# Language-model tower with a mixture of experts: rows split into 16-bit halves by token and turned by DMA

## The chip, the cores and the metric

One core of a Trainium2 chip runs the whole program. The metric is the device time of one execution in microseconds (us), lower being better. TensorE does the matrix products and the transposes, VectorE and ScalarE the elementwise work, GpSimd (POOL) elementwise work and all indirect transfers, SyncE (SP) issues most plain transfers.

## The reference, cut to what matters

```python
def tower(x, ...):                      # x: 64 sequences of 128 token ids
    h = emb[x] + pos                    # 8192 tokens, 256 features, float32
    for l in range(2):                  # attention layer, then MLP 256 -> 1024 -> 256
        h = layer_norm(h + attn(h) @ wo[l]); h = layer_norm(h + relu(h @ wup[l] + bup[l]) @ wdown[l] + bdown[l])
    h = h + gated_slot_attention(rmsnorm(h))
    xf = layer_norm(h)                  # the MoE's input
    scores = softmax(xf @ router_w)     # 8 experts, the best 2 of each token
    g, u = xf @ gate_w[e], xf @ up_w[e]
    routed = sum over the 2 experts of score * ((silu(g) * u) @ down_w[e])
    shared = (silu(xf @ sg_w) * (xf @ su_w)) @ sd_w
    return h + shared + routed
```

All is float32. The kernel gets near float32 from 16-bit products: it splits both operands into a high and a low float16 half and adds three products (high by high, high by low, low by high).

## The kernel before

**Stage one** works on groups of 256 tokens (G = 2 sequences of 128), 32 groups in all. A planner, `schedule`, takes a table of steps (`layer_rows`, `slot_rows`, `early_rows`, `stage_rows`), each with an engine letter (P TensorE, A ScalarE, D VectorE, G GpSimd, S SyncE's queue), an assumed duration and its predecessors, and works out one fixed order for every engine. Each engine runs its list strictly in order, with semaphores between them; a PSUM bank is assigned to each product. Several groups are in flight at once.

The steps around the change, for group g: `fnorm/D` (line 1701, called from line 1854) writes the normalized rows XN, a token on each partition. `mx/P` turns them with four 128x128 float32 transposes on TensorE (line 1212). `mx/A` copies the bank twice, to XF in float32 (line 1538) and to the high half XP[:, 0] (line 1428). `mx/D` (line 1859) writes the low half XP[:, 1]. `keep_x/S` stores XP to DRAM (`x_pairs`, line 1135). `router/P` multiplies XF by the router's weights in float32, eight products of 8 columns. Then the choice, the ranks (lines 1374 and 1375) and `scat/G` (line 1654) follow: four indirect transfers write each row of XN to the places of its two experts in DRAM (`xs_by_expert`). Ahead of that SyncE clears these places, 2 MB a group (line 1138), right after `keep_h/S`. XN may be written again only when the scatter of the group before has landed.

The first ten groups' shared-expert work is planned behind all else ("early" steps, lines 1395 and 1184 on TensorE). When the last group is ranked, VectorE works out tables of the expert tiles.

**The tile stage** runs 71 tiles of 256 rows, sorted by expert. For tile i, GpSimd gathers the rows into XR[i % 3] (`rows`, line 856, two transfers) and the weights into WB[i % 4] (`fetch`, line 848; a tile whose buffer already holds its expert moves nothing). TensorE turns the rows (`turn`, line 900, four float32 transposes), ScalarE and VectorE make the halves XT[i % 2] (lines 963 and 1013), TensorE runs the gate and up products (line 891, 24 of 256 columns) and the down products of the tile before (line 941, 12). SyncE stores each result (`y_by_slot`, line 825). TensorE's order is turn(n+1), gate_up(n), down(n-1); GpSimd's is fetch(i), rows(i+1), with fetch(i) waiting for down(i-4).

**The last stage** does the shared experts of the 22 other groups and combines.

Of the kernel before, what the change touches and what calls it, by code (L numbers as in the profile page):

```python
# [5 lines left out]
F32 = mybir.dt.float32  # L6
# [8 lines left out]
G = 2  # L15
# [72 lines left out]
def slot_rows():  # L88
# [68 lines left out]
    row("scat/G", 6.0, ["rank/D", "fnorm/D"])  # L157
# [28 lines left out]
OPENS |= {f"{n}/P": [n] for n in ("gx", "q", "k", "fv0", "fv1", "st", "gz", "gp", "o", "ot", "w", "mx")}  # L186
# [4 lines left out]
SHUTS |= {"decay/D": "D", "st/A": "st", "gp/A": "gp", "res./D": "w", "mx/A": "mx", "router/D": "rl", "rank/D": "rk"}  # L191
# [79 lines left out]
def build(nc, x, emb, pos, wq, wk, wv, wo, wup, bup, wdown, bdown, ga, ba, gm, bm,  # L271
# [17 lines left out]
    NWB, NXR, NHB, NAC, NYG = 4, 3, 3, 4, 3  # L289
# [3 lines left out]
    with ExitStack() as ctx:  # L293
# [16 lines left out]
        rw = sb("rw", [P, KB, NE])  # L310

# [116 lines left out]
        PPT, XF = (feat(cut()) for _ in range(2))  # L428
# [22 lines left out]
        XT = [pair(cut(), KB) for _ in range(2)]  # L451
# [10 lines left out]
        s_shi = sem("setup_hi_made")  # L462
        s_slo = sem("setup_lo_made")
        s_rawt = sem("raw_transposed")
        stage_full = [sem(f"expert_stage_full{n}") for n in range(NSTAGE)]
        stage_high = sem("expert_high_made")
        stage_low = sem("expert_low_made")
# [26 lines left out]
        xm_ready = sem("moe_x_ready")  # L494
# [3 lines left out]
        xn_ready = sem("moe_x_normed")  # L498
# [9 lines left out]
        t_full = sem("rows_transposed")  # L508
        xh_ready = sem("x_high_ready")
        xl_ready = sem("x_low_ready")  # L510
# [59 lines left out]
        def wait_staged(eng):  # L570
            eng.wait_ge(stage_low, 3 * NX)
            for n in range(NEW):
                eng.wait_ge(wt_stored[n], 16 * len(range(n, NX, NEW)))
# [11 lines left out]

        steps = [0]
# [13 lines left out]
        with nc.Block() as block:  # L600
# [73 lines left out]
            def _(dve):  # L674
# [124 lines left out]

        def operand_of(n):  # L800
            return XT[n % 2] if n < NT else XPB[(n - NT) // NSH % NHB]

        def later_stages_sp(sp):
# [3 lines left out]
            def load_h(u):  # L807
                sp.dma_start(flat(HB[u % NHB]), hd[NEARLY + u]).then_inc(hb_ready[u % NHB], 16)

# [13 lines left out]
            for i in range(NT):  # L823
                sp.wait_ge(y_ready, i + 1)
                sp.dma_start(yt[i * GT:(i + 1) * GT, :].rearrange("(j p) d -> p j d", p=P), tok(YB[i % 2])).then_inc(y_stored[i % 2], 16)
# [18 lines left out]
        def later_stages_pool(pool):  # L844
# [7 lines left out]
            def rows(i):  # L852
                if i >= NXR:
                    pool.wait_ge(t_full, i - NXR + 1)
# [32 lines left out]
        def later_stages_pe(pe):  # L887
# [6 lines left out]
            def turn(i):  # L894
                pe.wait_ge(xr_ready[i % NXR], 16 * G * (i // NXR + 1))
                if i >= 2:
                    pe.wait_ge(xl_ready, i - 1)
                for k in range(KB):
                    for j in range(G):
                        m = pe.transpose(bank[i % 2][:, k * GT + j * P:k * GT + (j + 1) * P],  # L900
                                         XR[i % NXR][:, j, k * P:(k + 1) * P], ident[:])
                m.then_inc(t_full, 1)

# [9 lines left out]
            def gate_up(n):  # L913
                if n < NT:
                    pe.wait_ge(xl_ready, n + 1)
# [29 lines left out]
            for b in range(2):  # L945
                pe.wait_ge(free[b], PER[b])
            turn(0)
            for b in range(2, 8):
                pe.wait_ge(free[b], PER[b])
            for n in range(NS + 1):  # L950
                if n + 1 < NT:
# [1015 lines left out]
```

## Time and profile before

| | |
|---|---|
| median of 3 runs | 2287.35 us (2286.7 to 2288.09) |
| the profiled execution | 2284.49 us, its span 2282.4 us |
| busy: PE, DVE, POOL, ACT | 94%, 77%, 66%, 60% of the span |
| mean granted clock of TensorE | 0.984 |
| stage one, the tile stage, the last stage | to about 1724 us, 1772 to about 2083 us, to the end |

The span runs from the first to the last instruction in the trace; the time of the execution is 2.1 us longer. A matmul's length in a row is its way through the pipeline (about 270 ns); how fast they follow each other is read from the starts of two rows. "Busy" of TensorE is thus near 100% wherever there is no gap. Busy times of the other engines are sums of instructions. Shares of the whole span are means over three stages with different limits.

### The profile page before, as it was taken

Reading aid. Unit: us, or ns where it says so; the run is one execution under the profiler, and the core shown is the slowest. Engines: PE = TensorE matmul, PEld = TensorE weight load, DVE = VectorE, ACT = ScalarE, POOL = GpSimd, SP = SyncE. Lnnn points to the kernel's source line nnn. Section 1 sums busy time; section 2 is a strip of 40 time slices with the busy share of each in tenths; the row PEclk is TensorE's granted clock in tenths of the full one; section 3 lists DMA queues with packets and bytes.
Section 4 is the critical chain, followed back from the end, with each engine's and each line's share of the span. In section 5 each row is a group of like instructions: output and inputs, shape, how many; then the busy total and the mean of one; then the engine's idle time right before and its main releaser. Section 6 shows DMA issues by size and latency. Waiting matters only on the chain. (4 is left out here: it accounts for less than half of the span.)

```text
span 2282.4 us, 52030 instructions
## 1 busy us (share of the span) xinstructions
PE 2152.0 (94%) x18981; PEld 1894.2 (83%) x18981; DVE 1765.2 (77%) x4217; ACT 1371.3 (60%) x3091; POOL 1506.6 (66%) x1349
## 2 busy tenths in 40 slices
PE   3389999999999999999999999999997999999998
PEld 2278888888888888888888888888786888888887
DVE  3456788888888888888888888889887566665777
ACT  3456676666766666766667766666642455554555
POOL 0277867777767777677777677766412566664776
PEclk9599999999999999999999999999998999999999
DMA  6800011122211123111222111123343655744775
GB/s 178 308 11 10 11 48 66 61 71 87 82 66 61 62 74 103 64 64 61 68 82 89 66 61 61 66 98 126 112 160 132 202 173 172 252 129 112 220 219 185
DMA packets 135867, 243.71 MB, mean 107 GB/s; under 512 B 22848, under 2 KB 63744, under 8 KB 135616
## 3 DMA queue, kind: packets, MB, share of 16 engines
q1 hardware_dynamic: 98736, 157.87, 19.7%
q0 software_dynamic: 32400, 81.06, 12.0%
q8 instruction: 155, 2.54, 0.5%
q10 hardware_dynamic: 4480, 1.46, 0.4%
q14 instruction: 96, 0.79, 0.1%
HBM read 137.55 MB, written 138.15 MB: 121 GB/s over the span
## 5 line engine op out<-in xcount | busy, mean ns | idle before, releaser
L1472 ACT ACTIVATE arena<-bank,bupc 128x256 f32<-128x256 f32 (+1 forms) x1024 | 391.5, 489 | 167.1 <-PE bank L1184 165.2
L1274 PE MATMUL bank<-Wdn,arena 128*128 128x256 f16 x3072 | 369.8, 274 | 1.0 <-DVE arena L1744 1.0
L1184 PE MATMUL bank<-arena,Wup 128*128 128x256 f16 x3072 | 363.0, 273 | 3.8 <-DVE arena L1706 3.8
L1184 PEld LDWEIGHTS bank<-arena,Wup 128*128 128x128 f16 x3072 | 300.0, 98 | 39.2 <-DVE arena L1706 3.1
L1274 PEld LDWEIGHTS bank<-Wdn,arena 128*128 128x128 f16 x3072 | 297.1, 99 | 38.7 <-DVE arena L1744 1.3
L891 PE MATMUL bank<-arena 128*128 128x256 f16 x2760 | 320.3, 273 | 7.6 <-DMA arena<-x_pairs 6.5
L1593 POOL TENSOR_SCALAR arena<-arena,mv_o,rstd_o 128x256 f32<-128x256 f32 x128 | 182.8, 1432 | 210.1 <-issue 200.7
L891 PEld LDWEIGHTS bank<-arena 128*128 128x128 f16 x2760 | 269.0, 98 | 40.8 <-DMA arena<-x_pairs 9.1
L1428 ACT ACTIVATE arena<-bank 128x512 f32<-128x512 f32 (+2 forms) x352 | 196.7, 562 | 101.6 <-PE bank L1184 58.5
L1744 DVE TENSOR_TENSOR arena<-arena 128x512 f16<-128x512 f32 x256 | 185.5, 733 | 49.9 <-ACT arena L1472 48.3
L1654 POOL DMA_INDIRECT xs_by_expert<-arena,cur x128 | 127.5, 996 | 95.0 <-issue 66.7
L1212 PE MATMUL bank<-ident,arena 128*128 128x128 f32 x1152 | 161.9, 276 | 25.7 <-DVE arena L1712 18.3
L856 POOL DMA_INDIRECT arena<-xs_by_expert,ridx x142 | 134.9, 950 | 73.5 <-issue 42.7
L1600 POOL TENSOR_TENSOR arena<-arena,gb 128x512 f32<-128x512 f32 x128 | 178.1, 1392 | 7.8
L1593 POOL TENSOR_SCALAR arena<-arena,mv_m,rstd_m 128x256 f32<-128x256 f32 x128 | 175.1, 1378 | 5.6 <-POOL rstd_m L1586 5.5
L1604 POOL TENSOR_TENSOR arena<-arena,gb 128x512 f32<-128x512 f32 x128 | 174.6, 1364 | 5.3
L941 PE MATMUL bank<-arena 128*128 128x256 f16 x1380 | 169.6, 273 | 5.9 <-DVE arena L1028 5.9
L882 POOL DMA_INDIRECT arena<-y_by_slot,yidx x128 | 134.1, 1048 | 61.4 <-issue 38.7
L975 ACT ACTIVATE arena<-arena 128x512 f16<-128x512 f32 x115 | 72.5, 630 | 168.8 <-DVE arena L1023 168.4
L1212 PEld LDWEIGHTS bank<-ident,arena 128*128 128x128 f32 x1152 | 134.3, 142 | 36.5 <-DVE arena L1712 19.4
L941 PEld LDWEIGHTS bank<-arena 128*128 128x128 f16 x1380 | 134.5, 98 | 22.6 <-DVE arena L1028 6.7
L1028 DVE TENSOR_TENSOR arena<-arena 128x512 f16<-128x512 f32 x115 | 79.6, 692 | 85.2 <-ACT arena L975 85.2
(217 smaller groups left out, 4685.6 us busy)
## 6 DMA issues: line engine op xcount, KB each, us to landing
xs_by_expert<-zero SPq DMA_DIRECT2D x32, 2048.0 KB, 7.9
y_by_slot<-arena SPq DMA_DIRECT2D x71, 256.0 KB, 2.3
h_rows<-arena SPq DMA_DIRECT2D x32, 256.0 KB, 2.1
x_pairs<-arena SPq DMA_DIRECT2D x32, 256.0 KB, 2.0
arena<-x_pairs SPq DMA_DIRECT2D x32, 256.0 KB, 4.7
arena<-h_rows SPq DMA_DIRECT2D x32, 256.0 KB, 5.0
out<-arena SPq DMA_DIRECT2D x32, 256.0 KB, 2.8
expert_weights<-arena SPq DMA_DIRECT2D x10, 768.0 KB, 5.1
```

The lines of the kernel that those rows point to most:

```text
L856: pool.indirect_dma_start(XR[i % NXR][:, j], None, xs, bass.IndirectOffsetOnAxis(ridx[:, i, j:j + 1], 0)).then_inc(xr_ready[i % NXR], 16)
L891: i = pe.matmul(dst, lhs, rhs, start=(n == 0), stop=(n == len(pairs) - 1))
L941: i = pe.matmul(bank[6 + use % 2][:, j * D:(j + 1) * D], h[:, c, k, j * P:(j + 1) * P], w[:, 2, a, k], start=opens and q == 0, stop=shuts ...
L1184: i = pe.matmul(dst, lhs, rhs, start=(n == 0), stop=(n == len(pairs) - 1))
L1212: i = pe.transpose(ps(g, name)[:, k * GT + j * P:k * GT + (j + 1) * P], src[:, j, k * P:(k + 1) * P], ident[:])
L1274: i = pe.matmul(ps(g, n)[:, j * D:(j + 1) * D], xa[:, k, j * P:(j + 1) * P], wa[:, k], start=q + j + k + p == 0, stop=q == 3 and j == G - ...
L1428: act.activation(dst, ps(g, name)[:] if src is None else src, ACT.Copy, **kw).then_inc(free[BANK[name, g]], 1)
L1472: i = act.activation(dst[:, m], ps(g, n)[:, m * GT:(m + 1) * GT], ACT.Relu, scale=IWS, bias=bupc[:, l, 2 * q + m:2 * q + m + 1])
L1593: i = pool.tensor_scalar(dst[:, j], src[:, j], mv[:, j, 0:1], rstd[:, j:j + 1], ALU.subtract, ALU.mult)
L1600: pool.tensor_tensor(dst, dst, gb[:, l, n:n + 1].to_broadcast([P, G, D]), ALU.mult).then_inc(pool_step, 1)
L1604: pool.tensor_tensor(dst, dst, gb[:, l, n:n + 1].to_broadcast([P, G, D]), ALU.add).then_inc(sem, 1)
L1744: dve.tensor_tensor(flat(AP[l][(4 * g + q) % NAP][:, 1]), flat(RT[l][q % 2]), flat(AP[l][(4 * g + q) % NAP][:, 0]), ALU.subtract).then_inc ...
```

## The change

In stage one the rows are no longer turned on TensorE. ScalarE writes the high half of XN as float16 (`mh/A`), VectorE the low half (`ml/D`), both by token into one buffer XNP. SyncE then issues two transposing transfers of 128 x 512 float16 from XNP to XP (`mt/S`). The router takes its products from the float16 halves (12 products of 8 columns), VectorE scales them. The scatter sends XNP's 1 KB rows, the two halves, in place of float32 rows. ScalarE's `mh` now waits for the scatter of the group before.

In the tile stage the gathered row holds the halves already. SyncE turns it with two transfers of 128 x 512 float16 into XT, now four buffers. TensorE's transposes, ScalarE's and VectorE's halving are gone. SyncE issues the store of tile i-6 behind the turn of tile i. GpSimd issues rows(i+1) ahead of fetch(i), and waits for the turn's landing before it gathers into the same buffer.

```diff
-    row("fnorm/D", .85, ["froot/G"], ["mx/P", "scat/G"])
-    row("mx/P", .45, ["fnorm/D"])
-    row("mx/A", 1.25, ["mx/P"], ["router/P", "keep_x/S"])
-    row("mx/D", .74, ["mx/A"])
-    row("keep_x/S", 2.5, ["mx/D"])
-    row("router/P", .95, ["mx/A"])
+    row("fnorm/D", .85, ["froot/G"], ["ml/D"])
+    row("mh/A", .62, ["fnorm/D"], ["mt/S", "scat/G"])
+    row("ml/D", 1.1, ["mh/A"])
+    row("mt/S", 3.0, ["ml/D"], ["router/P", "keep_x/S"])
+    row("keep_x/S", 2.5, ["mt/S"])
+    row("router/P", .7, ["mt/S"])
...
-    NWB, NXR, NHB, NAC, NYG = 4, 3, 3, 4, 3
+    NWB, NXR, NXT, NHB, NAC, NYG = 4, 3, 4, 3, 4, 3
...
+        XNP = cut().bitcast(F16).rearrange("p (j a d) -> p j a d", j=G, a=2)
...
+                dve.tensor_scalar(rwp[:, 0], rw[:], WS, None, ALU.mult)
...
+                dve.scalar_tensor_tensor(rwp[:, 1], rw[:], WS, rwp[:, 0], ALU.mult, ALU.subtract)
...
+        def turned(i):
+            return xt_ready[i % NXT], 16 * G * (i // NXT + 1)
...
+            def turn_rows(i):
+                sp.wait_ge(xr_ready[i % NXR], 16 * G * (i // NXR + 1))
+                if i >= NXT:
+                    sp.wait_ge(u_full, i - NXT + 1)
+                for j in range(G):
+                    sp.dma_start(XT[i % NXT][:, :, :, j * P:(j + 1) * P].rearrange("p a k t -> p (a k) t"),
+                                 XR[i % NXR][:, j].bitcast(F16), transpose=True).then_inc(xt_ready[i % NXT], 16)
...
+            for i in range(NT + NXT + 2):
+                if i < NT:
+                    turn_rows(i)
+                if i >= NXT + 2:
+                    keep_y(i - NXT - 2)
...
-                    pool.wait_ge(t_full, i - NXR + 1)
+                    pool.wait_ge(*turned(i - NXR))
...
-                fetch(i)
                 if i + 1 < NT:
                     rows(i + 1)
+                fetch(i)
...
+                def turn_x(g):
+                    if g:
+                        sp.wait_ge(*filled(g - 1, "rl"))
+                        sp.wait_ge(xp_stored, 16 * g)
+                    sp.wait_ge(xn_ready, 2 * g + 2)
+                    for j in range(G):
+                        sp.dma_start(XP[:, :, :, j * P:(j + 1) * P].rearrange("p a k t -> p (a k) t"),
+                                     XNP[:, j].rearrange("p a d -> p (a d)"), transpose=True).then_inc(xm_ready, 16)
...
-                            i = products(ps(g, "rl")[:, j * NE:(j + 1) * NE],
-                                         [(XF[:, k, j * P:(j + 1) * P], rw[:, k]) for k in range(KB)])
+                            i = by_token(ps(g, "rl")[:, j * NE:(j + 1) * NE], both(rwp), both(XP), j)
...
+                    if stem == "mh":
+                        after(xm_ready, 16 * G * g)
+                        after(xs_stored, 16 * G * 2 * g)
+                        act.wait_ge(xn_ready, 2 * g + 1)
+                        act.activation(XNP[:, :, 0], XN, ACT.Copy).then_inc(mh_made, 1)
...
+                    if stem == "ml":
+                        dve.wait_ge(mh_made, g + 1)
+                        dve.tensor_tensor(XNP[:, :, 1], XN, XNP[:, :, 0], ALU.subtract).then_inc(xn_ready, 1)
```

## Rows read from the trace of the kernel before

**Rows 1.** Page: busy time; one queue of part 3; two transfers of part 6 (last: us to landing).
```profile
PE 2152.0 (94%) x18981; PEld 1894.2 (83%) x18981; DVE 1765.2 (77%) x4217; ACT 1371.3 (60%) x3091; POOL 1506.6 (66%) x1349
...
q10 hardware_dynamic: 4480, 1.46, 0.4%
...
xs_by_expert<-zero SPq DMA_DIRECT2D x32, 2048.0 KB, 7.9
...
x_pairs<-arena SPq DMA_DIRECT2D x32, 256.0 KB, 2.0
```

**Rows 2.** Windows: stretch, length, busy by engine, clock, DMA share, GB/s.
```profile
900.00:1000.00 100.00, 100.00 (x895) 88.57 (x893) 87.22 (x227) 66.49 (x159) 76.10 (x66) 1.00 0.21 72
...
1700.00:1800.00 100.00, 83.58 (x705) 71.23 (x703) 69.05 (x160) 30.38 (x57) 36.62 (x37) 0.93 0.47 154
```

**Rows 3.** Timeline, stage one, groups 12 and 13: start us, us, engine, line, operation.
```profile
904.28 0.43 SPq L1138 DMA_DIRECT2D xs_by_expert<-zero  x1
...
907.67 0.73 DVE L1701 TENSOR_SCALAR arena<-arena,mv_f,rstd_f 128x256 f32<-128x256 f32 x2
...
918.70 0.58 ACT L1538 ACTIVATE arena<-bank 128x512 f32<-128x512 f32 x1
...
919.81 0.68 DVE L1859 TENSOR_TENSOR arena<-arena 128x512 f16<-128x512 f32 x1
...
928.07 0.95 PE L1184 MATMUL bank<-rw,arena 128*128 128x8 f32 x8
...
928.88 2.78 PE L1184 MATMUL bank<-arena,Wup 128*128 128x256 f16 x24
...
976.31 0.95 PE L1184 MATMUL bank<-rw,arena 128*128 128x8 f32 x8
```

**Rows 4.** Timeline of TensorE in the tile stage.
```profile
1865.00 0.60 PE L900 MATMUL bank<-ident,arena 128*128 128x128 f32 x4
1865.44 2.78 PE L891 MATMUL bank<-arena 128*128 128x256 f16 x24
1868.06 1.47 PE L941 MATMUL bank<-arena 128*128 128x256 f16 x12
1869.37 0.60 PE L900 MATMUL bank<-ident,arena 128*128 128x128 f32 x4
```

**Rows 5.** Line 900, all transposes of tiles: ns min/median/max, first and last start.
```profile
L900 PE MATMUL bank<-ident,arena x284: 272/273/332, 1772.4 to 2079.4; 128*128 128x128 f32 x142
```

**Rows 6.** Timeline of GpSimd in the tile stage.
```profile
1846.69 0.95 POOL L856 DMA_INDIRECT arena<-xs_by_expert,ridx  x1 [0.30 <-issue]
1848.49 1.01 POOL L848 DMA_INDIRECT arena<-expert_weights,widx  x1 [0.85 <-PE bank L941]
```

**Rows 7.** DMA queues, 1772 to 2080 us: packets, MB, share of engines.
```profile
q0 software_dynamic: 16320, 35.95, 39.1%
q1 hardware_dynamic: 19231, 19.40, 17.9%
```

**Rows 8.** Windows of 12 us in the tile stage, columns as in rows 2.
```profile
1844.00:1856.00 12.00, 12.00 (x112) 10.84 (x111) 7.85 (x12) 6.12 (x11) 8.34 (x9) 1.00 0.40 124
...
1952.00:1964.00 12.00, 12.00 (x112) 10.85 (x110) 7.59 (x11) 6.12 (x12) 8.45 (x9) 1.00 0.93 297
```

**Rows 9.** Timeline of TensorE, the rank products of group 30.
```profile
1705.33 0.17 PE L1374 MATMUL bank<-member,strict 128*128 128x16 f16 x1
...
1705.39 1.47 PE L1184 MATMUL bank<-Wao,arena 128*128 128x256 f16 x12
```

**Rows 10.** Timeline of all engines, the last group of stage one.
```profile
1715.04 0.74 DVE L1701 TENSOR_SCALAR arena<-arena,mv_f,rstd_f 128x256 f32<-128x256 f32 x2 [1.14 <-DMA xs_by_expert<-arena,cur]
...
1718.94 0.96 PE L1184 MATMUL bank<-rw,arena 128*128 128x8 f32 x8
```

**Rows 11.** Line 856, the gathers of rows.
```profile
DMA to landing us min/median/max: 2.5/3.5/6.8
```

**Rows 12.** Loads in 4-byte pieces, line 626: issue in ns min/median/max.
```profile
L626 ACTq DMA_DIRECT2D bupc<-in_L_tok_bup x2: 1587/1984/2382, 12.4 to 14.1; - x2
```

More of the change, by code:

```diff
@@ L156, in slot_rows @@
     row("rank/D", 1.35, ["rank/P"], ["scat/G"])
-    row("scat/G", 6.0, ["rank/D", "fnorm/D"])
+    row("scat/G", 6.0, ["rank/D", "ml/D"])
     row("gates/D", .6, ["rexp/A"])
@@ L190 @@
 SHUTS |= {f"{n}/D": n for n in ("gx", "q", "k", "fv0", "fv1", "A0", "A1", "gz", "B0", "B1", "o", "ot")}
-SHUTS |= {"decay/D": "D", "st/A": "st", "gp/A": "gp", "res./D": "w", "mx/A": "mx", "router/D": "rl", "rank/D": "rk"}
+SHUTS |= {"decay/D": "D", "st/A": "st", "gp/A": "gp", "res./D": "w", "router/D": "rl", "rank/D": "rk"}
 SHUTS |= {"el0/D": "eg0", "em0/D": "eu0", "el1/D": "eg1", "em1/D": "eu1", "ey/D": "ey"}
@@ L427, in build @@
         BT = cut(2).rearrange("p (a c t) -> p a c t", a=2, c=4)
-        PPT, XF = (feat(cut()) for _ in range(2))
+        PPT = feat(cut())
+        XNP = cut().bitcast(F16).rearrange("p (j a d) -> p j a d", j=G, a=2)
         O, TO, HO, XN = (tok(cut()) for _ in range(4))
@@ L450, in build @@
         XR = [tok(cut()) for _ in range(NXR)]
-        XT = [pair(cut(), KB) for _ in range(2)]
+        XT = [pair(cut(), KB) for _ in range(NXT)]
         YB = [cut() for _ in range(2)]
@@ L507, in build @@
         xr_ready = [sem(f"rows_ready{n}") for n in range(NXR)]
-        t_full = sem("rows_transposed")
-        xh_ready = sem("x_high_ready")
-        xl_ready = sem("x_low_ready")
+        xt_ready = [sem(f"rows_turned{n}") for n in range(NXT)]
         g_full = sem("gate_proj_done")
@@ L584, in att_dst @@
             return Wao[:, a, k]
+        NSET = 4 * NL + 5
         steps = [0]
@@ L892, in products @@
                 return i
[L894 to L902, printed above, removed]
             def proj(n, kind):
@@ L914, in gate_up @@
                 if n < NT:
-                    pe.wait_ge(xl_ready, n + 1)
+                    pe.wait_ge(*turned(n))
                     pe.wait_ge(w_ready[n % NWB], 16 * (n // NWB + 1))
@@ L1152, in _ @@
                 clear(0)
+                kept = [0]
                 for at, g in ORDER:
@@ L1176, in _ @@
                         sp.dma_start(ad[g], flat(HB[g % NHB])).then_inc(es_stored, 16)
+                        kept[0] += 1
                 later_stages_sp(sp)
@@ L1407, in do @@
                         early(g, n, stem, q)
-                    elif stem in ("mx", "router", "rank"):
+                    elif stem in ("router", "rank"):
                         moe(g, n, stem)
@@ L1533, in moe @@
                 def moe(g, n, stem):
-                    if stem == "mx":
-                        after(xp_stored, 16 * g)
-                        past(g - 1, "rl")
-                        act.wait_ge(*filled(g, n))
-                        act.activation(flat(XF), ps(g, n)[:], ACT.Copy)
-                        take(g, n, flat(XP[:, 0]))
+                    if stem == "mh":
[3 more added lines that the diff above has]
+                        act.activation(XNP[:, :, 0], XN, ACT.Copy).then_inc(mh_made, 1)
                     elif stem == "rexp":
```

86 lines of the change are left out of this document (31 added, 55 removed).

## The prediction, made before the changed kernel was run

> **What bounds the kernel now.** I began with the page's busy shares [rows 1]: TensorE is at 94%, VectorE at 77%, GpSimd at 66%. These are means over stages, so windows came next [rows 2]: in stage one's middle TensorE never rests while VectorE has 13% to spare, and between 1700 and 1800 us, where stage one drains, TensorE falls to 84%. The timeline of one group [rows 3] shows the period, from one router product to that of the next group: 976.31 - 928.07 = 48.24 us, without a gap on TensorE. So in stage one each TensorE microsecond removed from a group is worth 32.
>
> In the tile stage I read TensorE's timeline [rows 4]: transposes 0.44 us, gate and up 2.62, down 1.31, sum 4.37 us a tile, and the next tile starts at 4.37. The first and last transposes [rows 5] give 307.0 us for the stage; its first two tiles' transposes run back to back, so 69 periods share about 306.6 us, 4.44 each, and the stalls are (4.44 - 4.37) x 69 = 5 us. The reader is to see that TensorE bounds both stages, with three others close behind in the tile stage. GpSimd needs 2 x (0.95 + 0.30) + 1.01 + 0.30 = 3.81 us a tile [rows 6]. The DMA engines are busy 39.1 + 17.9 = 57% of the stage [rows 7], or 176 us of 308, with stretches from 0.40 to 0.93 [rows 8]. SyncE is free but for one store a tile.
>
> **The change, part by part.**
>
> *Stage one, TensorE.* The four transposes go, 0.44 us as in a tile, where the same four run from 1865.00 to 1865.44 [rows 4]. The router's eight float32 products took 928.88 - 928.07 = 0.81 us [rows 3]. Twelve float16 products of 8 columns replace them. Bounds: the two rank products, float16 with 16 columns, took 0.06 us together, 0.03 each [rows 9], giving 0.36 us; twelve of 256 columns take 1.31 [rows 4]. Few columns are nearest to the rank row, so I take 0.36, saving 0.45 (the dear end loses 0.50). Sum 0.89 us a group, x 32 = 28.5 us off (dear end: 0.44 - 0.50 = -0.06, or +2 us in all).
>
> *Stage one, ScalarE and VectorE.* ScalarE swaps two copies of 0.58 for one of about 0.6; VectorE swaps its 0.68 for a low-half subtraction of 0.68 up to the 1.1 that the planner allows [rows 3]. VectorE is at 87% of a period [rows 2]; it covers this. Priced at nothing; if VectorE became the bound, at most 0.4 x 32 = 13 us.
>
> *Stage one, SyncE's wait.* The turn is issued when the low half is done and lands T later; the router waits for it, and so does everything TensorE has queued behind the router. Before, 12.1 us passed from the start of fnorm (907.67) to the low half (919.81) and 7.6 us from the low half (end 920.49) to the router (928.07), nearly all of it queueing [rows 3]. The planner allows 3.0 us for the turn; with the 7.6 us of queue behind it, T may reach about 10.6 us before TensorE waits. The 2 MB clear is issued 3.4 us ahead of fnorm on the same queue [rows 3] and needs 7.9 us to land [rows 1], so it overlaps the turn by some 2 us. A plain 256 KB store lands in 2.0 us [rows 1]. I take T = 4 to 5 us, hidden. Behind it on SyncE stand the store of XP and the next group's transfers, which nobody needs soon.
>
> *The drain.* For the last group fnorm to router took only 3.9 us [rows 10], a bare chain. New: 0.73 + 0.6 + 0.7 + 4 + 0.1 = 6.1 us, 2.2 more, and once more because that fnorm waited 1.14 us for the scatter of the group before, which hangs on its own turn: +4.4 us. Early shared work may cover it; I charge 4. The two new setup operations on 16 columns cost 0.4.
>
> *Tile stage, TensorE.* 0.44 a tile: 69 x 0.437 = 30.2 us off, if nothing else ends last. ScalarE and VectorE lose work they had time for.
>
> *Tile stage, latency.* Rows are issued one tile earlier than before and two more buffers hold turned tiles. From the end of down(i-4), when fetch(i) goes out, to gate_up(i+2) lie four periods, 15.7 us; fetch and gather issue take 3.8, landing 3.5 to 6.8 [rows 11], leaving 5 to 8 us for a tile's turn. Hidden at T = 4.
>
> *Tile stage, DMA engines and SyncE's queue.* No row shows a transposing transfer, so I bound it. Cheap end: it moves like a plain one. A light window spends 0.40 x 4.37 = 1.75 us for 512 KB [rows 8], so 0.87 us for 256 KB. Then the stage's DMA work is 176 + 71 x 0.87 = 238 us inside 276: hidden on the mean, but heavy windows stand at 0.93 [rows 8] and go past 1, so I add 6 us of stalls. Middle: it moves in rows of 256 bytes, 512 pieces. The small-piece queue took 0.4% of 16 x 2282 us for 4480 packets [rows 1], 0.033 us each; 512 x 0.033 / 16 = 1.05 us a transfer, 2.1 a tile: 176 + 149 = 325 us, more than the 308 of today. Dear end: pieces of 32 bytes, 4096 of them, 8.4 us a transfer, 16.8 a tile. The issue side agrees: 1024 pieces took 1.98 us to issue [rows 12], so 512 take 1.0 and 4096 take 7.9. I take the cheap end, with both others kept. The light windows speak for it: rows of 1 KB already move there at a fair rate, and both ends lie in SBUF.
>
> A page bears on this. The Trainium skill, "DMA: Bandwidth & Descriptors", section "Latency and other measured facts", gives 261 GB/s for transposing transfers with a strided middle dimension: an estimate of 1.0 us a tile from it would make the stage's DMA work 247 us, still under TensorE's.
>
> **The sum.** -28.5 + 4 + 0.4 - 30.2 + 6 = -48.3 us on 2284.49, or 2236.2. The profiled execution lies 2.9 us under the median of the runs, so the median becomes 2239.
>
> **The rivals.**
>
> *A, it ends slower: SyncE's queue becomes the bound of the tile stage.* Both turns of a tile pass one after the other; with t for one transfer the stage takes 71 x 2t. It meets TensorE's new period at t = 1.97 us and eats the gain of stage one too from 71 x 2t = 308 + 24, t = 2.34 us. With 32-byte pieces (t = 8.4) the stage takes 1193 us, +885; T = 17 us passes stage one's 10.6 by 6, x 32 = +200; together near 3350 us. For it: a transpose must scatter each 16-bit element to another partition, and small pieces are dear here. Against: it would be the worst use of the queue that any row allows. The Trainium skill, "VectorE: DVE Perf Modes", section "The three transpose paths", gives 1309 ns for a 128x128 transpose by DMA against 390 on TensorE, and advises TensorE where PSUM will do; an estimate from it, if the blocks queued up, is 8 x 1.309 = 10.5 us a tile, 744 us for the stage and about 2700 in all.
>
> *B, the DMA engines bind.* With 256-byte pieces the stage takes 325 us or more, +17, with stage one at -24: 2280, up to 2310 when heavy windows cannot be evened out. For it: the heavy windows; against: two thirds of the windows are light.
>
> *C, a smaller gain.* GpSimd at 3.81 us a tile has 0.12 us to spare against 3.93, and the router's products may cost more than 0.36: 69 x 0.2 = 14 and half of 14 us lost: about 2262.
>
> *D, the turn in stage one is later than 10.6 us.* Each microsecond beyond costs 32; only A's prices reach it.
>
> **How the numbers follow.** The forecast, 2220 to 2255, has 0.52; C (to 2275) 0.08; B (2262 to 2320) 0.20; A 0.20. The range 2220 to 2330 leaves out A. A change of 0.2% (4.6 us) is what the measurement can tell. Faster: 0.52 + 0.08 + 0.06 of B = 0.66; the same 0.05 (B near 2287); slower 0.09 of B + 0.20 = 0.29. Signs differ, so the forecast's own range is 2220 to 2255.
>
> **What would show it.** The period between routers 47.3 to 47.7 us; the router's starts 0.36 us long; a transposing transfer's landing under 5 us; tiles every 3.93 us, GpSimd without its 0.85 us waits; TensorE waiting for turned rows only in heavy windows. Wrong if a transfer's landing or issue exceeds 2 us of queue time, if tiles come every 4.4 us or later with the DMA share near 1, or if gaps open on TensorE ahead of the router in stage one.

## The result, and the profile after

The changed kernel took 2333.52 us (median of 4 runs, 2319.64 to 2338.31) beside 2287.02 for the kernel before on the same chip: a ratio of 1.020, 95% interval 1.0151 to 1.025. It is slower by 46 us where 48 us of gain were forecast, and it lies above the range. The profiled execution took 2338.31 us, 53.8 more than the one of before; it was the longest of the four.

The page after, with the rows that answer to [rows 1]: busy time, the DMA packets, and queue 1, on which SyncE's transfers run.

```profile
PE 2113.4 (90%) x18697; PEld 1837.6 (79%) x18697; DVE 1713.9 (73%) x4148; ACT 1314.5 (56%) x2988; POOL 1518.3 (65%) x1349
...
DMA packets 247928, 270.69 MB, mean 116 GB/s; under 512 B 134912, under 2 KB 175808, under 8 KB 247680
...
q1 hardware_dynamic: 210800, 184.89, 26.3%
```

TensorE lost 39 us of busy time and the span grew by 54. The kernel before had 135867 packets, 22848 of them under 512 bytes; 206 transposing transfers (64 in stage one, 142 in the tile stage) added 112061, or 544 each: 128 KB in pieces of 256 bytes are 512, and the other 32 come with each transfer.

Stage one's period came out as forecast. The timeline after, SyncE's turn and TensorE's router of group 12, and the routers of the two groups that follow:

```profile
905.10 2.51 SPq L1126 DMA_TRANSPOSE arena<-arena  x2
...
921.27 0.45 PE L1184 MATMUL bank<-rwp,arena 128*128 128x8 f16 x12
...
968.57 0.45 PE L1184 MATMUL bank<-rwp,arena 128*128 128x8 f16 x12
...
1015.87 0.45 PE L1184 MATMUL bank<-rwp,arena 128*128 128x8 f16 x12
```

The period is 1015.87 - 968.57 = 47.30 us, where [rows 3] give 48.24. The turn is issued 16.2 us ahead of the router that needs it. The line of those transfers, over the whole kernel, says how long they take and who waited:

```profile
  PE bank L1184: 3.2, 4
...
DMA to landing us min/median/max: 2.4/2.5/4.6
```

In all of stage one TensorE waited 3.2 us for turned rows. The first tile's turn, between the stages, was not hidden:

```profile
1751.76 6.47 PE L910 MATMUL bank<-arena 128*128 128x256 f16 x34 [11.52 <-DMA arena<-arena]
```

TensorE waited 11.52 us for it. The tile stage itself is another matter. Windows after (columns as in [rows 2]):

```profile
900.00:1000.00 100.00, 100.00 (x917) 88.20 (x915) 88.33 (x238) 69.58 (x170) 74.95 (x65) 1.00 0.24 75
...
1800.00:1900.00 100.00, 75.16 (x624) 62.83 (x622) 34.85 (x51) 29.35 (x52) 52.39 (x54) 0.90 0.83 186
1900.00:2000.00 100.00, 76.14 (x628) 63.87 (x629) 36.74 (x54) 29.58 (x53) 51.28 (x52) 0.90 0.84 203
2000.00:2100.00 100.00, 81.76 (x690) 69.74 (x688) 38.28 (x56) 32.12 (x57) 55.59 (x57) 0.91 0.77 183
```

TensorE has gaps of a quarter of the time, and no other engine is full: the DMA share is 0.77 to 0.84. Where nothing is full, the engines must be waiting for each other in turn. To measure the stage on one yardstick, I take ScalarE's copy of a tile's down result ("take_y" in the code), from the first tile's to the last's. Before:

```profile
L981 ACT ACTIVATE arena<-bank x71: 578/592/593, 1782.6 to 2091.6; 128x512 f32<-128x512 f32 x71
```

That is 309.0 us. After:

```profile
L979 ACT ACTIVATE arena<-bank x71: 578/597/598, 1761.2 to 2146.6; 128x512 f32<-128x512 f32 x71
...
  DMA y_by_slot<-arena: 135.4, 42
```

It starts 21.4 us sooner and ends 55.0 later: 385.4 us, +76.4. The second line says what it waits for: a store of a tile's result, 135.4 us in 42 waits. The chain of waits of the stage, whole-stage sums (us, times, longest):

```profile
ACT arena L979 <- DMA y_by_slot<-arena: 135.4, 42, 12.1
...
POOL arena L867 <- PE bank L950: 108.2, 32, 9.5
...
PE bank L950 <- DVE arena L1018: 79.1, 27, 9.8
...
PE bank L910 <- DMA arena<-arena: 1.7, 1, 1.7
```

And SyncE's queue in the same stretch:

```profile
SPq L820 <- DMA arena<-xs_by_expert,ridx: 127.5, 53, 7.2
```

Within the stage TensorE hardly ever waits for turned rows (1.7 us), the wait that the prediction watched. ScalarE waits for stores, TensorE's down product (line 950) for ScalarE and VectorE, GpSimd's weight fetch for that down product, SyncE's turn for GpSimd's gathered rows. The store stands behind that turn on SyncE's queue, and the circle is closed. Once round in the timeline after:

```profile
1898.48 0.95 POOL L875 DMA_INDIRECT arena<-xs_by_expert,ridx  x1 [0.30 <-issue]
...
1905.83 2.54 SPq L820 DMA_TRANSPOSE arena<-arena  x2
1908.41 0.58 SPq L825 DMA_DIRECT2D y_by_slot<-arena  x1
...
1912.51 0.60 ACT L979 ACTIVATE arena<-bank 128x512 f32<-128x512 f32 x1 [3.18 <-DMA y_by_slot<-arena]
...
1916.56 1.83 PE L950 MATMUL bank<-arena 128*128 128x256 f16 x12 [2.34 <-DVE arena L1018]
...
1919.18 1.36 POOL L867 DMA_INDIRECT arena<-expert_weights,widx  x1 [3.29 <-PE bank L950]
1920.84 0.94 POOL L875 DMA_INDIRECT arena<-xs_by_expert,ridx  x1 [0.30 <-issue]
```

Rows of tile r are gathered (1898.48) and land; its turn is issued (7.35 us later) and behind it the store of tile r-6 (2.58). That store must land before ScalarE may write tile r-4 into the same one of two output buffers (4.10); behind that copy on ScalarE stands the silu of tile r-2, then its down product (4.05); it frees the weight buffer for the fetch of tile r+2 (2.62), and behind this fetch GpSimd gathers the rows of tile r+4 (1.66). Sum 22.36 us for four tiles, 5.59 a tile; the stage's mean is 385.4 / 70 = 5.51. Before, a store stood behind nothing but its own tile's copy, so no such circle existed.

### The profile page after: what moved, and what is told of

Its sections match the earlier page's. It is cut to its first block, busy times and chain, and to the rows that moved or that the text cites. A ratio compares the mean times of both kernels' runs of the same rounds, so it can differ in the third digit from the quotient of the medians.

```text
span 2336.6 us, 51420 instructions
## 1 busy us (share of the span) xinstructions
PE 2113.4 (90%) x18697; PEld 1837.6 (79%) x18697; DVE 1713.9 (73%) x4148; ACT 1314.5 (56%) x2988; POOL 1518.3 (65%) x1349
## 4 chain that ended last, share of the span: by engine, by line
PE 60%; DMA 8%; DVE 8%; issue 6%; POOL 4%; ACT 3%; SPq 2%; DVEq 0%; ACTq 0%; POOLq 0%
PE bank L1184 29%; PE bank L1274 12%; PE bank L1343 4%; PE bank L1212 4%; DMA y_by_slot<-arena 4%; DMA arena<-xs_by_expert,ridx 3%; PE bank L1320 3%; PE bank L950 2%; PE bank L1253 2%; SPq L820 2%; ACT arena L973 1%; DVE arena L1013 1%; DVE arena L1008 1%; PE bank L910 1%; POOL arena L875 1%
## 5 line engine op out<-in xcount | busy, mean ns | idle before, releaser
L910 PE MATMUL bank<-arena 128*128 128x256 f16 x2760 | 331.6, 278 | 19.6 <-DMA arena<-arena 13.2
L910 PEld LDWEIGHTS bank<-arena 128*128 128x128 f16 x2760 | 275.6, 100 | 60.5 <-issue 13.2
L1588 POOL TENSOR_SCALAR arena<-arena,mv_o,rstd_o 128x256 f32<-128x256 f32 x128 | 178.1, 1395 | 189.4 <-issue 180.2
L950 PE MATMUL bank<-arena 128*128 128x256 f16 x1380 | 182.3, 285 | 87.3 <-DVE arena L1018 83.7
L950 PEld LDWEIGHTS bank<-arena 128*128 128x128 f16 x1380 | 137.4, 102 | 116.8 <-DVE arena L1018 97.0
L1424 ACT ACTIVATE arena<-bank 128x512 f32<-128x512 f32 (+1 forms) x320 | 175.4, 556 | 92.1 <-PE bank L1184 59.5
L1008 DVE SCALAR_TENSOR_TENSOR arena<-arena,bank 128x512 f32<-128x512 f32 x115 | 78.8, 685 | 202.1 <-ACT arena L967 201.9
L1739 DVE TENSOR_TENSOR arena<-arena 128x512 f16<-128x512 f32 x256 | 187.1, 731 | 19.8 <-ACT arena L1468 19.7
L1212 PE MATMUL bank<-ident,arena 128*128 128x128 f32 x1024 | 141.9, 274 | 27.7 <-DVE arena L1707 17.2
L867 POOL DMA_INDIRECT arena<-expert_weights,widx x71 | 73.7, 1037 | 122.5 <-PE bank L950 108.2
```

The source lines that it names most:

```text
L910: i = pe.matmul(dst, lhs, rhs, start=(n == 0), stop=(n == len(pairs) - 1))
L950: i = pe.matmul(bank[6 + use % 2][:, j * D:(j + 1) * D], h[:, c, k, j * P:(j + 1) * P], w[:, 2, a, k], start=opens and q == 0, stop=shuts ...
L1212: i = pe.transpose(ps(g, name)[:, k * GT + j * P:k * GT + (j + 1) * P], src[:, j, k * P:(k + 1) * P], ident[:])
L1424: act.activation(dst, ps(g, name)[:] if src is None else src, ACT.Copy, **kw).then_inc(free[BANK[name, g]], 1)
L1588: i = pool.tensor_scalar(dst[:, j], src[:, j], mv[:, j, 0:1], rstd[:, j:j + 1], ALU.subtract, ALU.mult)
L1739: dve.tensor_tensor(flat(AP[l][(4 * g + q) % NAP][:, 1]), flat(RT[l][q % 2]), flat(AP[l][(4 * g + q) % NAP][:, 0]), ALU.subtract).then_inc ...
```

## The experiments

Two theories stood at the start. **Q, the queue:** the circle above sets the time. **D, the DMA engines:** the transfers of 256-byte pieces fill them (rival B of the prediction). In all that follows, "stage" is first to last take_y copy; it was 309.0 us before and 385.4 after. The kernel before had medians of 2284.41 to 2284.68 us beside these runs. Every stage time is that of one profiled execution, and executions of one kernel differ by several us (the change's by 19), so differences of a few us between stages say little.

| kernel | median us | ratio, 95% interval | stage us |
|---|---|---|---|
| stores issued by ScalarE | 2295.82 | 1.0048, 1.0032 to 1.0065 | 338.1 |
| stage one's part alone | 2315.07 | 1.0139, 1.0122 to 1.0156 | 308.3 |
| plain copies for turns | 2295.95 | 1.0053, 1.0033 to 1.0073 | 341.0 |
| four output buffers | 2287.34 | 0.9999, 0.9981 to 1.0017 | 345.3 |
| ScalarE stores, five row buffers | 2300.76 | 1.0094, 1.0062 to 1.0126 | 339.1 |
| stage one changed, tiles on TensorE in float16 | 2255.26 | 0.9872, 0.9856 to 0.9889 | 312.4 |
| ScalarE stores, plain copies | 2263.46 | 0.9909, 0.9883 to 0.9936 | 304.8 |
| ScalarE stores, few weights | 2240.64 | 0.9809, 0.9789 to 0.983 | 281.6 |
| few weights, SyncE's queue as changed | 2289.88 | 1.0027, 1.0014 to 1.0039 | 328.0 |
| ScalarE stores, each tile turned twice | 2494.59 | 1.0914, 1.0882 to 1.0946 | 525.9 |
| every other tile by DMA | 2302.11 | 1.0073, 1.005 to 1.0097 | 337.5 |

The take_y lines (first and last start) of five of them: ScalarE's stores; plain copies for turns; ScalarE's stores with plain copies; ScalarE's stores with few weights; few weights on SyncE's queue.

```profile
L976 ACT ACTIVATE arena<-bank x71: 577/578/597, 1763.7 to 2101.8; 128x512 f32<-128x512 f32 x71
...
L979 ACT ACTIVATE arena<-bank x71: 578/597/598, 1762.8 to 2103.8; 128x512 f32<-128x512 f32 x71
...
L976 ACT ACTIVATE arena<-bank x71: 577/578/597, 1762.0 to 2066.8; 128x512 f32<-128x512 f32 x71
...
L976 ACT ACTIVATE arena<-bank x71: 578/579/582, 1762.3 to 2043.9; 128x512 f32<-128x512 f32 x71
...
L979 ACT ACTIVATE arena<-bank x71: 577/597/598, 1763.5 to 2091.5; 128x512 f32<-128x512 f32 x71
```

### The stores on another queue

The changed kernel, but ScalarE issues each tile's store, so none stands behind a turn.

```diff
-            for i in range(NT + NXT + 2):
-                if i < NT:
-                    turn_rows(i)
-                if i >= NXT + 2:
-                    keep_y(i - NXT - 2)
+            for i in range(NT):
+                turn_rows(i)
...
+            def keep_y(i):
+                act.wait_ge(y_ready, i + 1)
+                act.dma_start(yt[i * GT:(i + 1) * GT, :].rearrange("(j p) d -> p j d", p=P), tok(YB[i % 2])).then_inc(y_stored[i % 2], 16)
...
+                if 2 <= n < NT + 2:
+                    keep_y(n - 2)
```

> The changed kernel with the tile stage's stores issued by ScalarE right after it has written the tile, not by SyncE behind the turn six tiles later. The transposing transfers stay as they are. In the profile the 71 tiles went from 309 to 385 us. Theory Q (a closed loop in SyncE's queue: the store of tile i-6 stands behind the turn of tile i, which waits for gathered rows, which wait for down(i-5), which needs the output buffer that the store frees; about 20 us per 4 tiles): the loop is cut, the tile stage falls to 290 to 305 us, the kernel to 2240 to 2260 us. Theory D (the DMA engines or the crossbar can't carry the added 256 KB a tile): the stage stays at 370 to 390 us, the kernel at 2320 to 2340.

Stage 338.1 us: 47.3 less than the change, still 29.1 more than before. That is neither Q's 290 to 305 nor D's 370 to 390. The medians of the two kernels lie only 37.7 us apart: in the profiled executions they are 40.7 apart, as the stage starts 2.5 us later here and what follows it takes 4 longer. The window of this run over its stage, columns as in [rows 2]:

```profile
1764.00:2102.00 338.00, 291.49 (x2525) 251.20 (x2526) 144.89 (x211) 120.71 (x211) 193.27 (x198) 0.95 0.98 215
```

Its DMA queues in the same stretch (packets, MB, share of 16 engines); q0 carries gathers and weights, q1 the turns, q10 ScalarE's stores:

```profile
q0 software_dynamic: 16167, 35.51, 45.7%
q1 hardware_dynamic: 73820, 18.26, 32.7%
q10 hardware_dynamic: 19040, 18.35, 19.4%
```

With the circle open the DMA engines are busy nearly all the time: 0.98. Such a share doesn't show alone that they set the pace; the light run below has 0.95 at TensorE's own pace. What shows it is that the stage shortens when their work is made less. The 134 turns in the stretch took 0.327 x 338 / 134 = 0.82 us of the 16 engines each, 1.65 a tile.

### Stage one's part alone

The changed stage one, with the rows scattered as float32 and the tile stage of before.

```diff
-    row("fnorm/D", .85, ["froot/G"], ["ml/D"])
-    row("mh/A", .62, ["fnorm/D"], ["mt/S", "scat/G"])
+    row("fnorm/D", .85, ["froot/G"], ["ml/D", "scat/G"])
+    row("mh/A", .62, ["fnorm/D"], ["mt/S"])
```

> Stage one's part of the change alone: rows halved by token, turned by DMA, router from float16 halves; the scatter sends the float32 rows again, and the tile stage is that of the kernel before, with TensorE's transposes. Theories Q and D alike say that the loss is all in the tile stage: the first tile starts 15 to 25 us earlier than before and the kernel takes 2262 to 2272 us. The rival, that stage one's turns cost what they save (contention or the drain), says 2280 to 2295.

2315.07 us, where the theories said 2262 to 2272 and the rival 2280 to 2295: both missed. Its period rose to 49.28 us, and VectorE's waits from 300 to 1500 us hold this line:

```profile
DVE arena L1712 <- DMA xs_by_expert<-arena,cur: 100.4, 23, 5.4
```

With XN scattered, fnorm has to wait for the scatter of the group before. The kernel before has the same wait, but in all its run it cost 1.1 us there: its last scatter of a group was issued at 899.58 and the next fnorm ran at 907.67, without waiting. Here these stand at 915.34 and 922.48, with a wait of 4.14 us: the fixed order worked out for this edit leaves too little room between the two. In the change the wait stands ahead of ScalarE's high half, and from 300 to 1700 us no such wait shows on ScalarE. So the run doesn't test stage one as changed; the float16 kernel below does. Its stage of 308.3 us says that the tile stage of before was restored.

### Plain copies in place of the turns

The changed kernel, each turn a plain copy of the same 128 KB in pieces of 256 bytes.

```diff
-                                 XR[i % NXR][:, j].bitcast(F16), transpose=True).then_inc(xt_ready[i % NXT], 16)
+                                 XR[i % NXR][:, j].bitcast(F16).rearrange("p (q t) -> p q t", t=P)).then_inc(xt_ready[i % NXT], 16)
```

> The changed kernel, but each transposing transfer of the tile stage is a plain SBUF to SBUF copy of the same 128 KB in 256-byte pieces (so the experts get rows that are not turned: the products are of other numbers, of the same size). Theory Q: the loop only gets shorter by the cheaper issue (1.26 us each, against 0.4 for a plain one) and landing, about 2 to 3 us of 21 per 4 tiles: stage 340 to 365 us, kernel 2295 to 2315. Theory D in the form that the crossbar is slow: the stage falls to 300 us or less, kernel 2240 to 2260. Theory D in the form that any 256 KB more a tile is too much: no change from 2333.

Stage 341.0 us, 44.4 less, with 100.6 us of waits for stores left and the DMA share at 0.75. This is Q's range: the circle is there without any transposing, and the transposing has a price of its own.

### Four output buffers

The changed kernel and its queues, but four buffers YB for two, so the store behind turn r frees the buffer of tile r-2.

```diff
-        YB = [cut() for _ in range(2)]
+        YB = [cut() for _ in range(4)]
```

> The changed kernel with four output buffers in place of two; every transfer stays on its queue and in its place. Theory Q: the loop now spans six tiles instead of four, so its 20 us allow 3.4 us a tile and it no longer ends last: stage 290 to 310 us, kernel 2240 to 2265. Theory D: no change, 2320 to 2340.

The same round now covers six tiles, 22.36 / 6 = 3.73 us, under TensorE's 3.93. The stage of the profiled execution, the longest of the eight (2275.47 to 2307.36 us), was 345.3 us, 40 less; the medians of the kernels lie 46 us apart. ScalarE still waited 67.5 us for stores, in 22 waits, so Q's 290 to 310 us were not reached. The DMA share over the stage was 0.99, about as with ScalarE's stores: both ways leave the DMA engines next. So a second way to open the circle gives 40 to 46 us where the first gave 38 to 47, and the loss isn't one of which engine issues the stores. Why its median ends 8 us ahead of the first's stays open.

### More row buffers

The first experiment with five buffers XR in place of three, since GpSimd waited 68.7 us for turns there before it could gather again.

```diff
-    NWB, NXR, NXT, NHB, NAC, NYG = 4, 3, 4, 3, 4, 3
+    NWB, NXR, NXT, NHB, NAC, NYG = 4, 5, 4, 3, 4, 3
```

> The kernel of e1 (stores issued by ScalarE; tile stage 338 us from the first taken tile to the last, kernel 2295.8) with five buffers for gathered rows in place of three. There GpSimd waited 69 us for turns before it could gather again, and TensorE 76 us in two rows for turned tiles. Theory R (what is left is the time a row buffer is held: gather, landing, wait, turn): the stage falls to 285 to 305 us, the kernel to 2245 to 2265. Theory D (what is left is the work of the DMA engines, whose share was 0.99 in that stage): no change, stage 325 to 345, kernel 2285 to 2300.

GpSimd's wait fell from 69 to 0.3 us, the DMA share was 1.00 and the stage stayed at 339.1. The buffers were not the limit; theory R fell.

### Tiles turned on TensorE as float16

Stage one as changed, so the gathered row holds both halves; the tile's rows are turned by eight float16 transposes, ScalarE and VectorE copy the halves out of PSUM, and all queues are those of before.

```diff
+            def turn(i):
+                pe.wait_ge(xr_ready[i % NXR], 16 * G * (i // NXR + 1))
...
+                for a in range(2):
+                    for k in range(KB):
+                        for j in range(G):
+                            c = (a * KB + k) * GT + j * P
+                            m = pe.transpose(b16[:, c:c + P], XR[i % NXR][:, j].bitcast(F16)[:, (a * KB + k) * P:(a * KB + k + 1) * P],
+                                             ident16[:])
```

> Stage one exactly as in the changed kernel (halves by token, turned by DMA, scattered as halves), but in the tile stage TensorE turns the gathered halves itself, eight 128x128 float16 transposes a tile, and ScalarE and VectorE copy one half each out of PSUM. Stores, buffers and queues of the tile stage are those of the kernel before. Theories Q, R and D all put the loss in the tile stage's transfers: stage one keeps its 21 us, and the stage takes 309 us if eight float16 transposes cost the 0.44 us of four float32 ones, 340 us at twice that: kernel 2262 to 2267, or 2292 to 2297. The rival, that halving by token or the DMA turns of stage one do harm later, says 2285 or more even with the transposes at 0.44.

2255.26 us, ratio 0.9872: faster than both kernels. TensorE's timeline in its tile stage, beside [rows 4]:

```profile
1851.31 0.61 PE L909 MATMUL bank<-ident,arena 128*128 128x128 f16 x8
1851.76 2.78 PE L897 MATMUL bank<-arena 128*128 128x256 f16 x24
1854.38 1.47 PE L950 MATMUL bank<-arena 128*128 128x256 f16 x12
1855.69 0.61 PE L909 MATMUL bank<-ident,arena 128*128 128x128 f16 x8
```

And the line of its transposes over the stage (ns min/median/max, first and last start), beside [rows 5]:

```profile
L909 PE MATMUL bank<-ident,arena x568: 216/220/315, 1745.4 to 2055.6; 128*128 128x128 f16 x190
```

Eight float16 transposes take 0.45 us, what four float32 ones took. The tile's period stays at 4.38. The stage runs 310.2 us from first to last transposes (307.0 before) and starts at 1745.4 where it started at 1772.4: the whole gain is stage one's, 27.0 us. This is what the theories said, and the rival (2285 or more) is out.

### ScalarE's stores with plain copies

The first experiment and the third together: no circle, no transposing, the same bytes in pieces of the same size.

```diff
-                                 XR[i % NXR][:, j].bitcast(F16), transpose=True).then_inc(xt_ready[i % NXT], 16)
+                                 XR[i % NXR][:, j].bitcast(F16).rearrange("p (q t) -> p q t", t=P)).then_inc(xt_ready[i % NXT], 16)
...
+                if 2 <= n < NT + 2:
+                    keep_y(n - 2)
```

> The kernel of e1 with each transposing transfer of the tile stage replaced by a plain SBUF to SBUF copy of the same 128 KB in 256-byte pieces (the experts get rows that are not turned). Theory D in the form that any 256 KB more a tile fills the DMA engines: stage 325 to 340 us, kernel 2285 to 2296. Theory X (a transposing transfer costs the engines or its neighbours more than a plain one): stage 285 to 305 us, kernel 2245 to 2260.

Stage 304.8 us where the transposing transfers had 338.1: 33.3 us for the transposing alone. The DMA share is 0.85 in place of 0.98. Beside the run with plain copies on the changed kernel, 341.0, it prices the circle again: 36.2 us there, so what the circle and the transposing cost depends on which is taken away first. The stage lies in theory X's range, the kernel 3 us above it. The queues of this run over its stage:

```profile
q0 software_dynamic: 16146, 35.46, 40.7%
q1 hardware_dynamic: 71175, 18.13, 26.2%
q10 hardware_dynamic: 19040, 18.35, 17.7%
```

In us of 16 engines (share x stretch of 305 or 338): the copies themselves 80, the turns 111; but the gathers and fetches on q0 rose too, from 124 to 154, and the stores on q10 from 54 to 66. Their packets are nearly the same in both, 16167 and 16146 on q0, 19040 on q10. Beside transposing transfers the others' packets take longer. In stage one, too, the 2 MB clears landed in 8.9 us beside the turns and in 7.9 before. "DMA: Bandwidth & Descriptors" of the Trainium skill, section "Back-pressure in remote DMA", tells of stalled writes that stall a DMA engine's other queues too; it speaks of transfers between cores, and whether that is what happens here no run shows.

### Few weights, with and without the queue's order

The first experiment with the weights fetched for the first four tiles only, and then the same on the changed kernel itself.

```diff
-                link(dve.tensor_tensor(trow[:, NWB:], te[:, NWB:], te[:, 0:NTP - NWB], ALU.is_equal))
+                link(dve.tensor_tensor(trow[:, NWB:], te[:, NWB:], te[:, NWB:], ALU.is_equal))
```

> The kernel of e1 in which only the first four tiles fetch weights; the fetches of all later tiles are issued, but every index is out of bounds, so nothing moves (those tiles use the first expert's weights). This leaves out some 22 fetches of 768 KB. Theory D: with a quarter of the stage's bytes gone, the DMA engines no longer end last: stage 280 to 295 us, kernel 2238 to 2253. Theory R or a fixed latency of the turn: the stage keeps most of its excess, 320 to 335 us.

> The changed kernel itself (stores on SyncE's queue behind the turns, two output buffers), in which only the first four tiles move weights; the later fetches are issued with indices out of bounds (those tiles use the first expert's weights). Theory Q+D (the loop through SyncE's queue needs about 14 us per 4 tiles when landings are short and over 20 us when the engines are full): without the weights the loop no longer ends last, the stage takes 281 to 295 us as in e8, kernel 2237 to 2255. The rival, that the loop alone costs its 45 us whatever the engines carry, says 325 us for the stage, kernel 2275 to 2290.

With ScalarE's stores the stage is 281.6 us. The forecast on this yardstick was 309.0 - 30.2 + 6 = 284.8, but with all weights moved; that the two agree is chance. TensorE's timeline shows the forecast 3.93 us a tile (1886.06 - 1882.12 = 3.94):

```profile
1882.12 2.78 PE L907 MATMUL bank<-arena 128*128 128x256 f16 x24
1884.74 1.47 PE L947 MATMUL bank<-arena 128*128 128x256 f16 x12
1886.06 2.78 PE L907 MATMUL bank<-arena 128*128 128x256 f16 x24
```

The DMA engines are still busy nearly all the time (last but one column):

```profile
1763.00:2044.00 281.00, 275.66 (x2517) 245.31 (x2515) 144.47 (x210) 119.41 (x210) 195.21 (x197) 1.00 0.95 195
```

Their work is about 0.95 x 281 = 267 us here, under TensorE's 276, and 0.98 x 338 = 331 us with all weights, above it: an estimate, as the time of a packet may itself depend on the traffic. With the store behind the turn the stage is 328.0, what the rival said and not the 281 to 295 that I expected. So the circle costs 46.4 us with light traffic and 47.3 with heavy. It doesn't live on the traffic, as I had come to hold: it is made mostly of fixed steps, 328.0 / 70 x 4 = 18.7 us a round against 22.0.

### Each tile turned twice

The first experiment, with two more transfers for each tile.

```diff
+                for j in range(G):
+                    sp.dma_start(XT[i % NXT][:, :, :, j * P:(j + 1) * P].rearrange("p a k t -> p (a k) t"),
+                                 XR[i % NXR][:, j].bitcast(F16), transpose=True).then_inc(xt_ready[i % NXT], 16)
```

> The kernel of e1 (stores issued by ScalarE), with each tile turned twice: when the first two transposing transfers have landed, the same two are issued again into the same buffer. Theory D: the DMA engines end last in e1, so 142 more transfers at the 0.8 us that one takes of all 16 engines add about 115 us: kernel 2395 to 2430. The rival, that e1's excess comes from the latency of single transfers and the engines have time to spare, says under 40 us more: 2300 to 2335, or, if SyncE's queue binds (two turns of 2.5 us and a landing of 2.5 to 5 us between them, 8 to 10 us a tile), 570 us and more for the stage, kernel above 2530.

Stage 525.9, +187.8 us for 142 transfers, 1.32 us each; the kernel's 2494.59 us lies between D's range and the rival's dear end, in neither. The DMA share fell to 0.78 here, as the second pair waits for the first to land: part of this price is waiting and not work, and it is no clean measure of a transfer's cost.

### Every other tile by DMA

The float16 kernel, with odd tiles turned by DMA and the stores on ScalarE: half the transposing for half of TensorE's saving.

```diff
+            for i in range(1, NT, 2):
+                sp.wait_ge(xr_ready[i % NXR], 16 * G * (i // NXR + 1))
...
+                    sp.dma_start(XT[i % NXT][:, :, :, j * P:(j + 1) * P].rearrange("p a k t -> p (a k) t"),
+                                 XR[i % NXR][:, j].bitcast(F16), transpose=True).then_inc(xt_ready[i // 2 % 2], 16)
...
+                fetch(i)
                 if i + 1 < NT:
                     rows(i + 1)
-                fetch(i)
```

> The kernel of e6 with every second tile turned by DMA instead of on TensorE: odd tiles by two transposing transfers from SyncE, even tiles by eight float16 transposes; stores issued by ScalarE, four buffers for turned tiles. TensorE then needs 3.93 + 0.22 = 4.15 us a tile, the DMA engines 176 + 71 x 0.8 = 235 us of 295. Theory D: both fit, the stage takes 295 to 305 us against 312 in e6, kernel 2238 to 2250. The rival, that a transposing transfer delays the gathers beside it so that even half of them cost more than they save, says 2256 to 2275.

2302.11 us, 47 more than the float16 kernel and above both what D and what its rival said. The DMA share over the stage is 0.73, so the engines aren't full on the mean; TensorE waited 29.2 us for turned rows in 8 waits, and after them the clock makes it worse. The place shown is one where weights are fetched (DMA share 1.03 in the gap). But the edit also puts GpSimd's fetch ahead of the next tile's gather again, as in the kernel before, which leaves a turn about one tile less time than in the change. How much of the lateness is the turn's and how much this order's, no run shows. Its timeline, TensorE:

```profile
1871.89 0.62 PE L920 MATMUL bank<-ident,arena 128*128 128x128 f16 x8 [0.39 <-DMA arena<-xs_by_expert,ridx]
1879.42 4.67 PE L908 MATMUL bank<-arena 128*128 128x256 f16 x24 [6.92 <-DMA arena<-arena]
...
1885.24 2.78 PE L908 MATMUL bank<-arena 128*128 128x256 f16 x24
```

After a wait of 6.9 us the same 24 products took 4.67 us, not 2.78. Windows of the first experiment around such a place (TensorE waits 4.82 us, then 24 products last 5.30) show why:

```profile
1884.50:1889.20 4.70, 0.00 (x0) 0.00 (x0) 0.69 (x1) 0.62 (x2) 0.00 (x0) 0.92 1.05 246
1889.30:1894.30 5.00, 5.00 (x24) 3.57 (x25) 0.69 (x1) 0.60 (x1) 3.84 (x4) 0.50 0.85 197
...
1896.00:1898.70 2.70, 2.70 (x27) 2.43 (x25) 1.14 (x2) 1.19 (x2) 1.34 (x2) 1.00 0.53 128
```

The granted clock is 0.50, the 1.2 GHz level, right after the gap, and back at 1.00 by 1896. At these two places the gap cost its own length and about 2 us more.

## Why the prediction failed

**Stage one held.** Forecast 0.89 us a group: measured 48.24 - 47.30 = 0.94. Twelve products of 8 float16 columns were put at 0.36 us by the rank products and took 0.31 (the next product starts at 921.58). T = 4 to 5 us was right: 2.5 of issue and 2.5 of landing. In the float16 kernel, which has stage one's change alone, the first tile's gate product starts at 1747.15, before at 1774.51: 27.4 us sooner, against 24.1 forecast. In the change it starts at 1751.76, 22.7 sooner. That this is near the forecast is partly luck: the period and the drain did better than said, and the 4.6 us lost again to the first tile's turn, with TensorE waiting 11.5 us for it, stood in no term.

**"Tile stage, latency" failed, by 47 us.** The step counted 5 to 8 us for a tile's turn between the rows' landing and TensorE's need and called it hidden. Behind the first tile TensorE indeed waited only 1.7 us for turned rows. But the turn was treated as a piece of latency alone. It is also an instruction that waits, on a queue that carried one store a tile, and of SyncE in the tile stage the prediction said only that it was free but for one store. For stage one it had asked what stands behind the turn and who needs it; here it did not ask. What was queued behind the waiting turn was the store of six tiles before, and who waits for that store is ScalarE, with two buffers. The round of 22.36 us over four tiles follows from this, and no term of the sum held it. Two experiments that open the circle in different ways (ScalarE's queue 47.3 us of the stage, four buffers 40) and one pair that prices it in light traffic (46.4) bear it out; with plain copies it is 36.2. Rival A had SyncE's queue as the bound, but by its rate: 2t over 3.93 us, while t was 1.26 and the queue issues only 3.1 of each 5.5 us. It decides by its order, a price none of the rivals had.

**"Tile stage, DMA engines and SyncE's queue" failed too, by 53 us.** The cheap end was taken, 0.87 us a tile. The packets say 256-byte pieces, the middle case, and the measured price is 1.65 us a tile, near its 2.1. The middle case gave a stage of 325 us; with the circle opened it was 338.1 with the DMA engines at 0.98, where the forecast was 284.8. The reason given for the cheap end, that light windows move rows of 1 KB at a fair rate, speaks of pieces that this transfer doesn't have. Of the 338.1 - 281.6 = 56.5 us over the stage with few weights, 33.3 are the transposing transfers' over plain copies of the same pieces; the other 23.2 are what the plain copies beside all the weight fetches take over the light run (304.8 - 281.6). The rate in the Trainium skill, "DMA: Bandwidth & Descriptors", section "Latency and other measured facts", made 1.0 us a tile; the runs showed 1.65. Its "VectorE: DVE Perf Modes", section "Rules for kernel authors", spoke against the change with TensorE where PSUM will do, and the runs agree (2255.26 us by that path), though not with the 8 x 1.309 us a tile that were worked out from the table in "The three transpose paths": TensorE hardly waited for turns in the stage at 5.5 us a tile.

**The sum in numbers.** Forecast 309.0 - 30.2 + 6 = 284.8 us for the stage; measured 385.4 = 281.6 (few weights, turns) + 23.2 (all weights for few, and plain copies for turns) + 33.3 (turns for plain copies) + 47.3 (the circle), one order of several. The first take_y came 21.4 us sooner, the stage took 76.4 more, the last stage 1.2 less: +53.8 in the profiled execution.

**The range.** It ended at 2330, with rival B up to 2320 and A priced at 2700 and more; nothing stood between, because each rival had one fault. The experiment without the circle, 2295.82 us, lies inside B; both faults together passed it. Of the prediction's signs of being wrong, tiles every 4.4 us or later came (5.5 us), but not with the DMA share near 1 (0.79 over the stage): that pointed away from B.

**Left open:** why gathers, fetches and stores take a quarter longer on the DMA engines beside transposing transfers (the stores' 19040 packets took 54 us beside plain copies, 66 beside turns, and 65 beside turns with few weights), and whether larger pieces would cure it; no run varied the piece size.

## What to carry to other kernels

Before moving work to another queue, write down what will stand behind each new waiting instruction there, who waits for that, and follow it until it ends or comes back to the start; if it comes back, add the steps once round and divide by the tiles that the buffers allow per round. That number stands beside the busy time of each engine, and here it was the larger one. And when a transfer's price is unknown, price it by the row whose pieces have its size, not by the one with the kindest rate: here small pieces said 2.1 us a tile, 1 KB rows 0.87, plain copies in 256-byte pieces took 1.19 and the turns 1.65.

## What the runs showed of the hardware

- A transposing transfer of 128 x 512 float16 within SBUF moves in 544 packets, takes 1.26 us to issue (a plain copy in 256-byte pieces 0.63) and, in quiet traffic, 2.5 us to land. It takes 0.82 us of the 16 DMA engines where the plain copy takes 0.60, and beside it gathers and weight fetches together took 24% more and stores 22% more.
- Eight float16 transposes of 128x128 take as long on TensorE as four float32 ones, 0.45 us. A row of two float16 halves is turned at the price of one of float32.
- After a gap of 4.8 us the granted clock of TensorE was 0.50 for the next 24 products, after one of 6.9 us it was 0.58 on the mean of them; each late tile cost about 2 us on top of the wait. The clock fell after a shorter gap as well: behind the 2.34 us of 1914 to 1916 in the change it was 0.82 and then 0.65, and the next 24 products took 4.14 us.
